# A DLRM tower on one core: one laid list of calls per engine, and widening as two 65-row passes

## The chip, the cores and the metric

The kernel runs on one NeuronCore of a Trainium2 chip. The metric is the device time of one execution in microseconds (us). The engines are TensorE (PE in the profile, PEld its weight loads), VectorE (DVE), ScalarE (ACT), GpSimd (POOL) and SyncE (SP).

## The reference

For each of 512 examples, with all numbers in float32:

```python
e = stack([tbl_k[ids[:, k]] for k in range(26)])     # 26 embedding rows of 64
x = layer_norm(dense @ Wd.T, gd, bd)                 # 1 dense token of 128
y = layer_norm(einsum('bnd,ed->bne', e, Ws), gs, bs)  # each row widened to 128, normed, * gs + bs
y = layer_norm(einsum('bne,pn->bep', y, Wsi), gsi, bsi)  # 26 tables mixed into 32 tokens
T = concat([x, y])                                   # 33 tokens of 128
Z = T @ T.T, lower triangle only                     # 528 products
out = layer_norm(Zflat @ Wl.T, gl, bl), first 384 columns
h = relu([out, dense] @ W_top1 + b_top1); h = relu(h @ W_top2 + b_top2); return h @ W_top3
```

The bias `bs` of the second norm, mixed over the tables, becomes the outer product of `bs` with the column sums of the centred `Wsi`: one constant 128 x 32 matrix, which has to be added to every example's tokens.

## The kernel before

The batch is cut into 4 tiles (`t`) of 128 examples, each in two halves of 64 that lie side by side in the partitions (64 numbers of a row for half 0, 64 for half 1). A tile is cut into 4 chunks (`m`) of 16 examples per half. The rows of a tile are 13 groups of 128 (rows run over examples and tables); chunk 0 brings four new groups and chunks 1 to 3 three each (`PAIRS`).

**GpSimd** gathers: for each group and half one indirect DMA of 128 rows (line 310), 26 a tile, 104 in all. There is one buffer for rows; a gather of tile `t`, chunk `m` waits until `mix_tables(t-1, m+1)` is done (line 306; for chunk 3, until that of chunk 3 is done).

**Per chunk**, the work goes back and forth between the engines: PE transposes the rows (`transpose_rows`, line 378), ACT copies them out (`rows_out`, 701), PE multiplies with the quadratic form (`quad_rows`, 387), DVE multiplies and sums (`row_products` 1123, `row_sums` 1131), ACT takes the root (`row_root` 727), DVE inverts and scales the rows (`scale_rows` 1138, 1140), PE mixes the tables (`mix_tables` 396), ACT copies the mixture to `mix` (`mix_move` 706), PE widens it from 64 to 128 (`widen` 409), ACT squares (`square` 749), DVE sums (`token_variance` 1147), ACT roots (755), DVE inverts and writes the tokens (`make_tokens` 1161), PE multiplies each example's tokens with each other (`token_products` 432), and ACT copies the result (`gram_move` 733).

**The bias `bs`.** Before each `widen`, ACT writes the constant matrix into the two PSUM banks of `p_y` (`seed_tokens`, line 720, one write of 128x512 for each half), and `widen` adds to it: four matmuls of 64 rows and 256 columns, alternately on partitions 0 to 63 and 64 to 127. Only the last chunk, (3, 3), does it otherwise: `mix_last` and `ws_last` have a 65th row, with the column sums in the one and `bs` in the other, and `widen_last` (422) is one matmul of 65 rows and 512 columns for each half. `mix_move_last` (711) copies 64 partitions at a time for it.

**Per tile**, after its fourth chunk: `features` (a stream transpose of DVE, 1170), `pair_features` (1179), `turn_features` (PE transposes, 444 to 448), `features_out`, four blocks of `interact` (459, 461), `interactions_out`, squares, `sum_squares` (1184), `feature_variance` (469), `feature_root`, `invert_deviation` (1189), `top1` (476), `scale_first_layer`, `first_layer`, `relu1`, `top2` (486), `relu2`, `top3` (554), `outputs`. For the last tile functions of their own (`turn_last_features` to `last_outputs`, lines 493 to 548 on PE) cut this chain finer; `top2(2)` and `top3(2)` of tile 2 stand between them.

**What sets the order.** Each engine runs its own list in order; semaphores alone tie them. For tiles 0 and 1 the lists come out of `step(t, m)`, a fixed pattern with the chunk before, the second and the third before, with set-up work put between the steps; for tiles 2 and 3 they are written out call by call. Set-up work is: means and projections (`make_proj`), `dense_token`, `dense_share`, `selectors`, `pair_sums`, `extra_weights` (352), `top_bias`, `turn_bias`, `scale_pairs`, `scale_top`, `add_bias`. SP issues the loads in order; the top layers' weights wait for the rows of the first chunk (line 284).

## Time and profile before

| | |
|---|---|
| three executions, median (lowest to highest) | 176.59 us (175.39 to 176.62) |
| the profiled execution, its own time | 175.36 us |
| span of the profiled execution | 173.6 us |
| mean granted clock of PE | 0.951 |
| busy: PE, PEld, DVE, ACT, POOL | 146.9, 116.9, 116.1, 96.4, 101.3 us |

The span is the time between the first and the last instruction of the profile; the execution's own time has some 1.8 us more around it. Busy shares are averages over stages with different limits. A line is a line of the kernel before; a tile is named as in the program.

### The profile page before, as it was taken

The page shows a single profiled execution, that of the slowest core. Times are in us where ns is not written, and L with a number is a line of the kernel's source. Part 1 is how long each engine was busy: PE and PEld are TensorE (multiplying, and loading weights), DVE is VectorE, ACT ScalarE, POOL GpSimd, SP SyncE. Part 2 cuts the span into 40 slices and gives each one's busy share as a digit, 9 for nine tenths or more (in the row PEclk, how much of TensorE's full clock was granted, in tenths as well). Part 3 has the DMA queues.
Part 4 walks back from the last instruction along what each step waited for, and adds up shares of the span by engine and source line. Part 5 has one row for each costly group of instructions (what it writes and reads, how often), then busy time and mean ns, then how long its engine had stood idle before and what let it go on. Part 6 is the DMA issues. An engine that isn't in the chain of part 4 may idle for free.

```text
span 173.6 us, 4665 instructions
## 1 busy us (share of the span) xinstructions
PE 146.9 (85%) x1868; PEld 116.9 (67%) x1868; DVE 116.1 (67%) x228; ACT 96.4 (56%) x217; POOL 101.3 (58%) x109
## 2 busy tenths in 40 slices
PE   0799859879589976682999999979899999998994
PEld 1444355559185754652989978769788777878992
DVE  1289897666837888946069989646789866663450
ACT  3024127666538588783549578674766778432141
POOL 3777777777777777777777777777777100000000
PEclk9999987997969999996599999999999999999999
DMA  5993811111111111111111111111111000000000
...
DMA packets 5276, 8.48 MB, mean 49 GB/s; under 512 B 1891, under 2 KB 2277, under 8 KB 5126
## 3 DMA queue, kind: packets, MB, share of 16 engines
...
q1 hardware_dynamic: 1926, 4.76, 8.2%
...
## 4 chain that ended last, share of the span: by engine, by line
POOL 57%; issue 19%; PE 17%; DMA 2%; DVE 2%; ACT 1%; POOLq 1%; DVEq 0%; ACTq 0%
POOL rows L310 57%; PE p_a L459 2%; PE p_q L527 2%; PE p_mix L396 2%; DMA rows<-in_table,idx 1%; PE p_y L512 1%; PE p_b L486 1%; PE p_rt L545 1%; DMA ids_sb<-in_ids 1%; PE p_g L432 1%; DVE zb L1170 1%; POOLq L69 1%; PE p_a L554 1%; PE p_y L409 1%; PE p_a L461 1%
## 5 line engine op out<-in xcount | busy, mean ns | idle before, releaser
L310 POOL DMA_INDIRECT rows<-in_table,idx x104 | 100.7, 968 | 31.7 <-issue 31.4
L1147 DVE TENSOR_REDUCE y_var<-sq 128x16 f32<-128x512 f32 x32 | 20.6, 678 | 8.9 <-ACT sq L749 8.6
L396 PE MATMUL p_mix<-proj,rows 128*128 128x192 f32 (+4 forms) x128 | 24.2, 341 | 0.0
L396 PEld LDWEIGHTS p_mix<-proj,rows 128*128 128x128 f32 x128 | 22.5, 220 | 0.7 <-DVE rows L1140 0.6
L378 PE MATMUL p_rt<-setup_a_sb,rows 128*128 128x128 f32 x52 | 9.9, 308 | 14.2 <-DMA rows<-in_table,idx 14.2
L409 PE MATMUL p_y<-mix,ws_g 64*128 64x256 f32 x120 | 19.5, 413 | 1.8 <-ACT p_y L720 1.6
L749 ACT ACTIVATE sq<-p_y 128x512 f32<-128x512 f32 x30 | 16.5, 591 | 6.4 <-PE p_y L409 6.4
L1161 DVE TENSOR_TENSOR tok<-p_y,y_inv 128x512 f32<-128x512 f32 x30 | 19.6, 685 | 0.4
L378 PEld LDWEIGHTS p_rt<-setup_a_sb,rows 128*128 128x128 f32 x52 | 6.2, 154 | 20.1 <-issue 19.4
L720 ACT ACTIVATE p_y<-seed 128x512 f32<-128x512 f32 x30 | 17.4, 599 | 2.0 <-DVE tok L1161 1.9
L387 PE MATMUL p_q<-quad,rows_t 128*128 128x128 f32 x104 | 15.9, 295 | 0.6 <-ACT rows_t L701 0.6
L701 ACT ACTIVATE rows_t<-p_rt 128x384 f32<-128x384 f32 (+1 forms) x16 | 8.3, 516 | 14.4 <-PE p_rt L378 14.4
L1123 DVE TENSOR_TENSOR prod<-p_q,rows 128x384 f32<-128x384 f32 (+1 forms) x16 | 9.4, 585 | 9.8 <-PE p_q L387 9.8
L409 PEld LDWEIGHTS p_y<-mix,ws_g 64*128 64x128 f32 x120 | 12.2, 193 | 5.0 <-issue 1.8
L387 PEld LDWEIGHTS p_q<-quad,rows_t 128*128 128x128 f32 x104 | 14.4, 209 | 1.6 <-ACT rows_t L701 0.8
L432 PE MATMUL p_g<-tok 128*32 128x34 f32 x1024 | 14.1, 202 | 0.9 <-DVE tok L1161 0.5
L432 PEld LDWEIGHTS p_g<-tok 128*32 128x32 f32 x1024 | 11.5, 112 | 3.8 <-issue 1.2
L459 PE MATMUL p_a<-zt,wp 128*128 128x128 f32 x96 | 13.3, 281 | 0.6 <-ACT wp L772 0.6
L459 PEld LDWEIGHTS p_a<-zt,wp 128*128 128x128 f32 x96 | 12.0, 194 | 1.6 <-ACT zt L796 0.9
L706 ACT ACTIVATE mix<-p_mix 128x512 f32<-128x512 f32 x15 | 8.9, 591 | 7.4 <-PE p_mix L396 7.3
L1154 DVE RECIPROCAL y_inv<-y_std 128x32 f32<-128x32 f32 x16 | 5.6, 348 | 8.8 <-ACT y_std L755 8.3
L733 ACT ACTIVATE grams<-p_g 128x272 f32<-128x272 f32 x16 | 10.2, 637 | 2.1 <-PE p_g L432 2.0
...
## 6 DMA issues: line engine op xcount, KB each, us to landing
rows<-in_table,idx POOLq DMA_INDIRECT x104
...
```

Source lines behind the costliest of these rows:

```text
L310: pool.indirect_dma_start(out=rows[:, g, half, :], out_offset=None, in_=table, in_offset=bass.IndirectOffsetOnAxis(ap=idx[:, t, c:c + 1], ...
L378: mm = pe.transpose(p_rt[:, i * P:(i + 1) * P], rows[:, g, :, :].rearrange("p h d -> p (h d)"), ident)
L387: mm = pe.matmul(p_q[:, i * P:(i + 1) * P], rows_t[:, i, :], quad[:, :], start=True, stop=True)
L396: mm = pe.matmul(p_mix[:, lo:hi], rows[:, g, :, :].rearrange("p h d -> p (h d)"), proj[:, g, j0:j1, :], start=(i == 0), stop=(i == len(NEE ...
L409: mm = pe.matmul(y_half(t, m, half)[:, lo:lo + COLS // 2], ws_g[d, :], mix[d, lo:lo + COLS // 2], start=False, stop=True, skip_group_check ...
L432: mm = pe.matmul(p_g[32 * j:32 * j + 32, s * GRAM:(s + 1) * GRAM], tok[:, m % 2, b, 2:GRAM], tok[:, m % 2, b, :], start=True, stop=True)
L459: pe.matmul(to[:, o * P:(o + 1) * P], wp[:, c, o * P:(o + 1) * P], zt[:, c, :], start=(c == 0), stop=False)
L720: act.activation(y_half(t, m, half).rearrange("p (b q) -> p b q", q=PROJ), seed[:, :].unsqueeze(1).broadcast_to([P, EX, PROJ]), ACT.Copy). ...
L733: act.activation(grams[:, :, m * SLOTS:(m + 1) * SLOTS].rearrange("p c s -> p s c"), p_g[:, 0:SLOTS * GRAM].rearrange("p (s c) -> p s c", ...
L749: act.activation(sq[:, half * COLS:(half + 1) * COLS], y_half(t, m, half), ACT.Square, scale=float(PROJ) ** -0.5).then_inc(y_squared, 1)
L1147: dve.tensor_reduce(y_var[:, half * EX:(half + 1) * EX], sq[:, half * COLS:(half + 1) * COLS].rearrange("p (b q) -> p b q", q=PROJ), AX.X, ...
L1161: dve.tensor_tensor(tok[:, m % 2, b, 2:GRAM], y_half(t, m, half).rearrange("p (b q) -> p b q", q=PROJ), y_inv[:, b].unsqueeze(2).broadcast ...
```

## The change

The functions `step` go. Each engine has one list of calls for all four tiles and the set-up. All chunks are widened as the last one was: `mix` and `ws_g` get a 65th row, `mix_move` copies half by half, `seed_tokens` and the tensors for the last chunk go, and `bs` comes in the set-up block A (128 more columns) instead of by its own transfer. The conditions that stood between the steps move into the functions that need them. The core of the diff:

```diff
@@ -147,9 +146,7 @@
         q_var = sb("q_var", [P, 4, 2])
         q_std = sb("q_std", [P, 4, 2])
         q_inv = sb("q_inv", [P, 4, 2])
-        mix = sb("mix", [P, COLS])
-        ws_last = sb("ws_last", [D_SP + 1, E])
-        mix_last = sb("mix_last", [D_SP + 1, 2, EX, PROJ])
+        mix = sb("mix", [D_SP + 1, 2, EX, PROJ])
...
@@ -390,7 +381,9 @@
             def mix_tables(t, m):
 
                 pe.wait_ge(rows_scaled, n(t, m))
-                free_after(pe, mix_out, n(t, m) - 1)
+                if (t, m) == (0, 1):
+                    pe.wait_ge(proj_ready, 2)
+                free_after(pe, mix_out, 2 * n(t, m) - 2)
                 for i, g in enumerate(NEEDS[m]):
                     lo, hi, j0, j1 = chunk_cols(g, m)
                     mm = pe.matmul(p_mix[:, lo:hi], rows[:, g, :, :].rearrange("p h d -> p (h d)"),
@@ -398,34 +391,25 @@
                                    skip_group_check=True)
                 mm.then_inc(mix_done, 1)
 
-            def widen(t, m):
-
-                pe.wait_ge(mix_out, n(t, m))
-                for piece in range(2):
-                    for half in range(2):
-                        if piece == 0:
-                            pe.wait_ge(y_seeded, 2 * n(t, m) - 1 + half)
-                        d, lo = slice(half * D_SP, (half + 1) * D_SP), piece * COLS // 2
-                        mm = pe.matmul(y_half(t, m, half)[:, lo:lo + COLS // 2], ws_g[d, :],
-                                       mix[d, lo:lo + COLS // 2], start=False, stop=True, skip_group_check=True)
-                        if piece == 1:
-                            mm.then_inc(y_done, 1)
-
-            def widen_last(halves=range(2)):
-
-                t, m = TILES - 1, CHUNKS - 1
-                pe.wait_ge(bs_in, 16)
-                pe.wait_ge(last_ready, 1)
+            def widen(t, m, halves=range(2)):
+
+                if (t, m) == (0, 0):
+                    pe.wait_ge(dense_out, 2)
                 for half in halves:
-                    pe.wait_ge(mix_last_out, half + 1)
-                    pe.wait_ge(prod_done, n(t, m))
-                    pe.matmul(y_half(t, m, half), ws_last[:, :], mix_last[:, half, :, :].rearrange("p b q -> p (b q)"),
+                    pe.wait_ge(mix_out, 2 * n(t, m) - 1 + half)
+                    if (t, m) == (TILES - 1, CHUNKS - 1):
+                        pe.wait_ge(prod_done, n(t, m))
+                    else:
+                        free_after(pe, tok_made, 2 * n(t, m) - 3 + half)
+                    pe.matmul(y_half(t, m, half), ws_g[:, :], mix[:, half, :, :].rearrange("p b q -> p (b q)"),
                               start=True, stop=True).then_inc(y_done, 1)
 
             def token_products(t, m):
 
                 pe.wait_ge(tok_made, 2 * n(t, m))
                 pe.wait_ge(x_put, n(t, m))
+                if (t, m) == (0, 0):
+                    pe.wait_ge(dense_out, 3)
                 free_after(pe, gram_out, n(t, m) - 1)
                 for b in range(2 * EX):
                     j, s = b % 4, (EX // 4) * (b // EX) + b % EX // 4
@@ -439,6 +423,7 @@
                 pe.wait_ge(zb_made, t + 1)
                 if t == 0:
                     pe.wait_ge(wf_ready, 1)
+                    pe.wait_ge(x_ready, TILES)
                 if to is p_a:
                     free_after(pe, out_put, t)
                 pe.transpose(to_b[0:EXTRA, 0:P], zb[:, 0:EXTRA], ident)
@@ -471,6 +456,8 @@
             def top1(t, blocks=range(HT)):
                 to, _, zc, _ = places(t)
                 pe.wait_ge(zc_out, t + 1)
+                if t == 0:
+                    pe.wait_ge(top_ready, 3)
                 for h in blocks:
                     for k in range(3):
                         mm = pe.matmul(to[:, h * P:(h + 1) * P], w1[:, k, h * P:(h + 1) * P], zc[:, k, :],
@@ -481,6 +468,8 @@
             def top2(t, blocks=range(H2 // P)):
                 _, to_b, _, h1 = places(t)
                 pe.wait_ge(h1_out, t + 1)
+                if t == 0:
+                    pe.wait_ge(w2_in, 32)
                 for o in blocks:
                     for k in range(HT):
                         mm = pe.matmul(to_b[:, o * P:(o + 1) * P], w2[:, k, o * P:(o + 1) * P], h1[:, k, :],
...
             dense_share(0)
             pe.wait_ge(a_in, 16)
             pe.wait_ge(quad_ready, 1)
-            pe.wait_ge(seed_ready, 2)
+            pe.wait_ge(bs_ready, 1)
             pe.wait_ge(proj_ready, 1)
             dense_share(1)
-            step(0, 0)
+            dense_share(2)
+            transpose_rows(0, 0)
+            quad_rows(0, 0)
             dense_share(3)
-            pe.wait_ge(dense_out, 2)
-            step(0, 1)
             top_bias()
-            pe.wait_ge(proj_ready, 2)
-            step(0, 2)
+            transpose_rows(0, 1)
             turn_bias()
-            step(0, 3)
-            extra_weights([0, 1])
-            step(1, 0)
-            extra_weights([2, 3])
-            step(1, 1)
-            step(1, 2)
-            pe.wait_ge(x_ready, TILES)
-            step(1, 3)
-            pe.wait_ge(top_ready, 3)
-            pe.wait_ge(w2_in, 32)
+            quad_rows(0, 1)
+            mix_tables(0, 0)
+            extra_weights([0])
+            extra_weights([1])
+            transpose_rows(0, 2)
+            widen(0, 0)
+            quad_rows(0, 2)
+            mix_tables(0, 1)
+            extra_weights([2])
+            extra_weights([3])
+            mix_tables(0, 2)
+            transpose_rows(0, 3)
+            widen(0, 1, [0])
+            quad_rows(0, 3)
+            token_products(0, 0)
+            widen(0, 1, [1])
+            mix_tables(0, 3)
+            widen(0, 2)
+            transpose_rows(1, 0)
+            token_products(0, 1)
+            quad_rows(1, 0)
+            widen(0, 3, [0])
+            transpose_rows(1, 1)
+            widen(0, 3, [1])
+            quad_rows(1, 1)
+            mix_tables(1, 0)
+            token_products(0, 2)
+            widen(1, 0)
+            mix_tables(1, 1)
+            transpose_rows(1, 2)
+            token_products(0, 3)
+            quad_rows(1, 2)
+            token_products(1, 0)
+            widen(1, 1)
+            turn_features(0)
+            transpose_rows(1, 3)
+            interact(0, [0])
+            mix_tables(1, 2)
+            token_products(1, 1)
+            quad_rows(1, 3)
+            widen(1, 2)
+            interact(0, [1, 2])
+            mix_tables(1, 3)
...
             widen(2, 3)
             quad_rows(3, 0)
-            interact(1, [1, 2, 3])
+            feature_variance(1)
+            top1(1, [0, 1, 2, 3])
             transpose_rows(3, 1)
+            mix_tables(3, 0)
             quad_rows(3, 1)
-            mix_tables(3, 0)
+            widen(3, 0)
+            top2(1)
+            mix_tables(3, 1)
+            top3(1)
+            transpose_rows(3, 2)
             token_products(2, 3)
-            feature_variance(1)
-            widen(3, 0)
-            top1(1, [0, 1, 2, 3])
-            transpose_rows(3, 2)
-            mix_tables(3, 1)
             quad_rows(3, 2)
+            widen(3, 1)
             token_products(3, 0)
-            widen(3, 1)
-            top2(1)
+            mix_tables(3, 2)
             transpose_rows(3, 3)
-            top3(1)
-            mix_tables(3, 2)
+            turn_features(2)
             quad_rows(3, 3)
-            turn_features(2)
             token_products(3, 1)
             widen(3, 2)
+            interact(2, [0])
             mix_tables(3, 3)
-            interact(2, [0])
-            widen_last()
-            interact(2, [1, 2])
+            interact(2, [1])
+            widen(3, 3)
+            interact(2, [2])
             token_products(3, 2)
             interact(2, [3])
             token_products(3, 3)
@@ -667,20 +670,19 @@
             last_interact(0)
             last_interact(1)
             last_interact(2)
+            last_variance(0)
             last_interact(3)
-            last_top1(0, [0, 1])
-            last_variance(0)
-            last_top1(0, [2, 3])
-            last_top1(1)
             last_variance(1)
             last_variance(2)
+            last_top1(0)
             last_variance(3)
+            last_top1(1)
             last_top1(2)
             last_top2_bias()
             top2(2)
             last_top2(0)
+            top3(2)
             last_top2(1)
-            top3(2)
             top3(3)
...
-            def mix_move(t, m):
+            def mix_move(t, m, halves=range(2)):
                 act.wait_ge(mix_done, n(t, m))
-                free_after(act, y_done, 2 * n(t, m) - 2)
-                act.activation(mix[:, :], p_mix[:, :], ACT.Copy).then_inc(mix_out, 1)
-
-            def mix_move_last(halves=range(2)):
-                act.wait_ge(mix_done, n(TILES - 1, CHUNKS - 1))
                 for half in halves:
-                    act.activation(mix_last[0:D_SP, half, :, :].rearrange("p b q -> p (b q)"),
-                                   p_mix[half * D_SP:(half + 1) * D_SP, :], ACT.Copy).then_inc(mix_last_out, 1)
-
-            def seed_tokens(t, m, halves=range(2)):
-
-                if t == 0 and m == 0:
-                    act.wait_ge(seed_ready, 1)
-                for half in halves:
-                    free_after(act, tok_made, 2 * n(t, m) - 3 + half)
-                    act.activation(y_half(t, m, half).rearrange("p (b q) -> p b q", q=PROJ),
-                                   seed[:, :].unsqueeze(1).broadcast_to([P, EX, PROJ]), ACT.Copy).then_inc(y_seeded, 1)
+                    free_after(act, y_done, 2 * n(t, m) - 3 + half)
+                    act.activation(mix[0:D_SP, half, :, :].rearrange("p b q -> p (b q)"),
+                                   p_mix[half * D_SP:(half + 1) * D_SP, :], ACT.Copy).then_inc(mix_out, 1)
 
...
             dense_move(0)
             dense_move(1)
-            step(0, 0)
-            step(0, 1, lambda: dense_move(3))
+            put_dense_token(0, 0)
+            put_dense_token(0, 1)
+            dense_move(2)
+            rows_out(0, 0)
+            dense_move(3)
             bias_move()
-            step(0, 2, lambda: scale_top(0), lambda: scale_top(1))
-            step(0, 3, lambda: scale_top(2), lambda: add_bias(0))
-            step(1, 0, lambda: add_bias(1))
-            step(1, 1, lambda: scale_pairs(0), lambda: scale_pairs(1))
-            step(1, 2, centre_extra, lambda: scale_pairs(2))
-            step(1, 3, lambda: scale_pairs(3), lambda: [add_bias(2), add_bias(3)])
+            row_root(0, 0)
+            rows_out(0, 1)
+            scale_top(0)
+            scale_top(1)
+            scale_top(2)
+            add_bias(0)
+            mix_move(0, 0, [0])
+            add_bias(1)
+            mix_move(0, 0, [1])
+            rows_out(0, 2)
+            row_root(0, 1)
+            square(0, 0, [0])
+            add_bias(2)
+            square(0, 0, [1])
+            row_root(0, 2)
...
-            relu1(1)
+            put_dense_token(3, 1)
             square(3, 1)
+            row_root(3, 2)
+            put_dense_token(3, 2)
             gram_move(3, 0)
-            row_root(3, 2)
-            relu2(1)
             token_root(3, 1)
-            outputs(1)
+            mix_move(3, 2, [0])
             rows_out(3, 3)
-            mix_move(3, 2)
-            put_dense_token(3, 1)
-            seed_tokens(3, 2)
+            mix_move(3, 2, [1])
+            features_out(2)
+            put_dense_token(3, 3)
+            gram_move(3, 1)
             row_root(3, 3)
-            features_out(2)
             square(3, 2)
-            mix_move_last()
             token_root(3, 2)
-            put_dense_token(3, 2)
-            square(3, 3, [0])
-            put_dense_token(3, 3)
-            square(3, 3, [1])
-            gram_move(3, 1)
+            mix_move(3, 3)
+            square(3, 3)
             token_root(3, 3)
             gram_move(3, 2)
             interactions_out(2)
@@ -1005,8 +1026,8 @@
             last_relu1(0)
             last_relu1(1)
             relu2(2)
+            outputs(2)
             last_relu2()
-            outputs(2)
...
 
+            dve.tensor_copy(ws_g[D_SP:D_SP + 1, :], bs_row)
             dve.wait_ge(col_sums, 1)
-            dve.tensor_scalar(seed[:, :], p_q[:, 0:PROJ], bs, None, ALU.mult).then_inc(seed_ready, 1)
             for half in range(2):
-                i = dve.tensor_copy(mix_last[D_SP:D_SP + 1, half, :, :],
+                i = dve.tensor_copy(mix[D_SP:D_SP + 1, half, :, :],
                                     p_q[D_SP:D_SP + 1, 0:PROJ].unsqueeze(1).broadcast_to([1, EX, PROJ]))
-            i.then_inc(seed_ready, 1)
+            i.then_inc(bs_ready, 1)
 
             def dense_token(t):
...
             dve.wait_ge(b_in, 16)
-            selectors()
             dense_token(0)
             dense_token(1)
-            step(0, 0)
             make_proj(LAST_OF[0] + 1, GROUPS)
+            selectors()
             dense_token(2)
-            step(0, 1, lambda: pair_sums([0]))
-            step(0, 2, finish_bias)
-            step(0, 3, lambda: pair_sums([1, 2, 3]))
-            step(1, 0, lambda: dense_token(3))
-            step(1, 1, extra_sums)
-            copy_last_weights()
-            step(1, 2)
-            step(1, 3)
-            dve.wait_ge(share_ready, HT)
+            dense_token(3)
+            row_products(0, 0)
+            row_sums(0, 0)
+            pair_sums([0])
+            scale_rows(0, 0)
+            finish_bias()
+            pair_sums([1])
+            row_products(0, 1)
+            pair_sums([2])
+            row_sums(0, 1)
+            pair_sums([3])
+            scale_rows(0, 1)
...
             features(2)
+            row_sums(3, 2)
             token_variance(3, 1, [0])
-            row_sums(3, 2)
+            scale_rows(3, 2)
             token_variance(3, 1, [1])
-            scale_rows(3, 2)
+            pair_features(2)
             invert_token_deviation(3, 1)
-            pair_features(2)
             make_tokens(3, 1)
             row_products(3, 3)
             row_sums(3, 3)
             scale_rows(3, 3)
             token_variance(3, 2)
             invert_token_deviation(3, 2)
-            make_tokens(3, 2, [0])
+            make_tokens(3, 2)
             token_variance(3, 3)
-            make_tokens(3, 2, [1])
             invert_token_deviation(3, 3)
             make_tokens(3, 3)
             sum_squares(2)
             features(3)
             pair_features(3)
+            invert_deviation(2)
             last_features_out()
-            invert_deviation(2)
+            scale_first_layer(2)
+            first_layer(2)
             last_interactions_out(1)
             last_interactions_out(2)
             last_interactions_out(3)
-            scale_first_layer(2)
-            first_layer(2)
```

## Rows read from the trace of the kernel before

**Rows 1.** The page, chain that ended last, its shares by engine:
```profile
POOL 57%; issue 19%; PE 17%; DMA 2%; DVE 2%; ACT 1%; POOLq 1%; DVEq 0%; ACTq 0%
```

**Rows 2.** The page, groups by line (busy us, mean ns, idle before):
```profile
L310 POOL DMA_INDIRECT rows<-in_table,idx x104 | 100.7, 968 | 31.7 <-issue 31.4
...
L409 PE MATMUL p_y<-mix,ws_g 64*128 64x256 f32 x120 | 19.5, 413 | 1.8 <-ACT p_y L720 1.6
...
L720 ACT ACTIVATE p_y<-seed 128x512 f32<-128x512 f32 x30 | 17.4, 599 | 2.0 <-DVE tok L1161 1.9
```

**Rows 3.** Timeline of GpSimd, first gather of tile 1 (start, length, idle before):
```profile
36.91 0.94 POOL L310 DMA_INDIRECT rows<-in_table,idx  x1 [0.30 <-issue]
```

**Rows 4.** Chain of waits from 134 us to the end (start, length, what):
```profile
134.41 2.42 DMA rows<-in_table,idx
...
137.49 0.53 PE p_a L554 x4
138.02 1.29 PE p_mix L396 x8
139.31 0.67 PE p_q L387 x6
...
140.98 0.70 PE p_g L432 x57
141.68 1.06 PE p_y L409 x8
...
145.20 0.86 PE p_rt L422 x2
...
150.94 0.24 PE p_a L461 x2
...
153.48 1.31 DVE zb L1170
...
155.53 0.30 PE p_rt L496
...
166.24 1.98 PE p_b L486 x16
...
171.71 0.28 DVE y_sb L1244
```

**Rows 5.** Timeline of TensorE, the transposes behind the last landing:
```profile
136.97 0.52 PE L378 MATMUL p_rt<-setup_a_sb,rows 128*128 128x128 f32 x3 [0.33 <-DMA rows<-in_table,idx]
```

**Rows 6.** Timeline of VectorE in the last tile:
```profile
141.75 0.56 DVE L1140 TENSOR_TENSOR rows<-rows,q_inv 128x384 f32<-128x384 f32 x1
...
149.97 0.68 DVE L1161 TENSOR_TENSOR tok<-p_q,y_inv 128x512 f32<-128x512 f32 x1
```

**Rows 7.** Timeline of TensorE, transposes that waited for a landing:
```profile
38.30 0.88 PE L378 MATMUL p_rt<-setup_a_sb,rows 128*128 128x128 f32 x3 [1.14 <-DMA rows<-in_table,idx]
...
70.84 0.52 PE L378 MATMUL p_rt<-setup_a_sb,rows 128*128 128x128 f32 x3 [1.97 <-DMA rows<-in_table,idx]
...
81.24 1.09 PE L378 MATMUL p_rt<-setup_a_sb,rows 128*128 128x128 f32 x4 [3.23 <-DMA rows<-in_table,idx]
...
103.86 0.52 PE L378 MATMUL p_rt<-setup_a_sb,rows 128*128 128x128 f32 x3 [0.31 <-DMA rows<-in_table,idx]
```

**Rows 8.** Busy time by window (PE, PEld, DVE, ACT, POOL), PE's granted clock, DMA:
```profile
38.50:41.50 3.00, 3.00 (x13) 3.00 (x13) 1.58 (x4) 0.86 (x3) 2.39 (x3) 0.50 0.15 33
...
79.50:86.00 6.50, 4.76 (x78) 4.39 (x79) 2.39 (x5) 1.79 (x4) 4.80 (x6) 0.50 0.15 28
```

**Rows 9.** Timeline of VectorE in the set-up:
```profile
13.64 0.16 DVE L1077 TENSOR_TENSOR small<-setup_b_sb 128x4 f32<-128x4 f32 x1
...
16.88 0.93 DVE L1070 RECIPROCAL xt<-x_std 128x128 f32<-128x128 f32 x1
...
20.00 0.68 DVE L1123 TENSOR_TENSOR prod<-p_q,rows 128x512 f32<-128x512 f32 x1
...
22.61 1.95 DVE L1052 TENSOR_TENSOR proj<-setup_a_sb 128x1728 f32<-128x1728 f32 x1
```

368 lines of the change are left out of this document (201 added, 167 removed).

## The prediction

> **What bounds the kernel now.** I read the chain of waits first: 57% of the span is one GpSimd line, the gathers [rows 1]. The groups by line then say how it runs: 104 gathers of 968 ns with 31.7 us of idle between them, of which 31.4 us is issue [rows 2]. No gather ever waited for the mixing matmul that frees its buffer, so the stream is back to back, about 1.25 us each. The gather that opens tile 1 starts at 36.91 [rows 3]; the last one is issued at 134.41 and has landed at 136.83 [rows 4]. Nothing on PE, ACT or DVE can bring this moment forward; it can only be put off.
>
> From there the chain is PE almost without a break up to the store of the output at 171.71 [rows 4]. PE was waiting for this landing, by 0.33 us [rows 5], so it brought no backlog of its own, but what its list holds behind the last transpose is then paid pass by pass. Two questions follow: what does the new list leave behind the last landing, and does PE still arrive there in time?
>
> **The change, part by part, at the end.** Before, `transpose_rows(3, 3)` is followed by `top3(1)` (0.53) and `mix_tables(3, 2)` (1.29) [rows 4]. The new list has both ahead of it: 1.82 us leave the tail. The rest of the list behind it holds the same passes in a slightly other order (the feature transposes go ahead of the quadratic pass, `interact(2, [1])` ahead of the last widening).
>
> `widen(3, 2)` becomes two 65-row passes. As four 64-row pieces it took 1.06 [rows 4]. The last chunk already has the new form: 0.86 for its first half, the second alike [rows 4], so 1.73 a chunk, 0.67 more. Net, PE's list behind the landing is 1.82 - 0.67 = 1.15 us shorter. The halves of the old form start at partitions 0 and 64 and run beside each other: a piece is 413 ns long by itself [rows 2], and eight of them took 1.06. The Trainium skill ("TensorE: Matmul & The Clock Gate", "Part 3: Packing small matmuls") says that matmuls on different row groups run at the same time, and that a short contraction alone takes as long as a full one; this speaks against the change. Taken as full overlap it would make the joined form cost twice 1.06 and put the end 0.4 us later than my sum; the row of the 65-row pass decides for 0.67.
>
> Now the waits. `interact(2, [3])` ended at 151.18 [rows 4]; it now ends at 150.03. The last widening ended at 146.93; less 1.15, plus one quarter of `interact` (1.11) that now stands before it, 146.89. The last tokens were ready at 150.65 [rows 6], 3.72 after that pass, some of it spent behind a token write of chunk (3, 2) that now comes earlier; so 150.3 to 150.6. `token_products(3, 3)` thus waits 0.3 to 0.6 where it was PE-bound. From its place at 151.18 PE needed 4.35 to the last feature transposes at 155.53 [rows 4], an estimated 4.0 of it passes; so PE gets there at about 154.4. The other road there is `interact`'s end, copy, squares, `sum_squares`, stream transpose, `pair_features`, the same 4.35 us, which now begin at 150.03: 154.4 too. Against 155.53 that is **1.1 us earlier**. `invert_deviation(2)`, now ahead of `last_features_out`, fits in DVE's wait for those transposes. Behind them the last stage has the same passes on a PE without gaps; swapping variances, `last_top1` and `top3(2)` moves no sum: 0, between 0.5 lost and 0.3 won.
>
> **Does PE arrive in time?** Widening costs 15 x 0.67 = 10 us more PE. Its cover is PE's waits for landings, so I check the tightest stretch, from the landing at 70.84 to that at 103.86 [rows 7]. Ahead of the transpose at its end the new list has also done `top2(0)` (1.98), `top3(0)` (0.53), the feature transposes (139.98 to 140.98, 1.0) and a mix (1.29), 4.8 us [rows 4]. At its start it was ahead by a feature transpose and a token product (1.0 + 0.70). So it must place 3.1 us more, and 2.7 us for four widenings: 5.8. There is room: PE idled 3.23 and 0.31 there [rows 7], and from 79.5 to 86 it ran at clock 0.50, 1.2 GHz, where 4.76 us of busy time [rows 8] are 2.4 at full. Together 5.9, just enough. The wait of 3.23 is filled by the new list, so I expect that fall of the clock to go. The next three stretches, six or eight gathers of 1.25 long, ask by the same durations an estimated 9.9 of 10, 6.4 of 7.5 and 7.7 of 7.5 us: a slip made early is caught up in the second.
>
> In the last one the cover is thin. Chunk (3, 2) lands six gathers before the last, at 129.4. Transposes, `token_products(2, 3)` and the quadratic pass follow to about 131.5, two passes of PE's top layers delaying the first by 0.3. Its rows are ready 2.3 us later where DVE is free (139.98 to 142.31 [rows 4, 6]); here the stream transpose of `features(2)`, 1.31 [rows 4], and a half of `token_variance(3, 1)` stand between, so 135.4, and mixing ends at 136.7. The transpose starts at 136.97. **Margin 0.3 us**; past it the saving shrinks one for one.
>
> **ScalarE and VectorE.** ScalarE loses 30 bias writes, 17.4 us at 599 ns [rows 2]; its 15 copies of the mixture become 30 of half the partitions, 15 more of at most a bias write's length, 9.0: 8.4 us less. It is not the bound, so 0 in itself; where its copies release a waiting PE it helps up to 0.3. DVE loses a seed and a weight copy: 0, covered by set-up waits. A row of the set-up block grows by 128 columns, one small transfer goes: 0, between -0.1 and +0.3 on the first landings. The gathers do not move; but their mean of 968 ns is over the usual 0.94, 2.9 us of stretch in all, and a different neighbourhood can move that by half a microsecond either way.
>
> **The new lists at the start.** DVE's first row product goes behind the projections, the selectors and all four dense tokens. From 13.64: selectors 3.24, two tokens 3.12 twice, projections 1.95, so 25.1 instead of 20.00; product to scaled rows 2.7 (20.00 to 22.70, behind which the projections began), and one pair sum over 512 columns, taken at the product's 0.68 [rows 9]: 28.4. PE then does mix 1.29, `extra_weights` 0 and 1 (taken as two 512-column passes of 0.86), transposes 0.52, widening 1.73, quadratic pass 0.67, mix (0, 1) 1.29: ready at 35.6. The gather at 36.91 waits for that mix, as before, and can take it up to 36.6 without stopping. Cost 0, slack 1.0.
>
> **The sum.** Profiled span 173.6 less 1.1 is 172.5; 175.36 less 1.1 is 174.3. This execution stands with the lowest shown (175.39), the other two are at 176.6; the middle of these four is 176.0. Less 1.1: **174.9 us**.
>
> **Rivals.**
> 1. *More than that* (0.17): the tokens are not late, PE stays the bound and the tail is 1.5 shorter, and runs at the upper level of the spread no longer occur. 173.2 to 174.2. For it: ScalarE has 8.4 us less; PE is ahead of its old list by one chunk.
> 2. *No saving* (0.12): PE or DVE brings 1 to 1.5 us of delay to the last landing, the margin being 0.3. 176.0.
> 3. *The gather stream stalls at tile 1* (0.13, the one that ends slower): `mix_tables(0, 1)` is later than 36.6. It decides once the set-up lists slip by over 1.0 us. The price goes one to one through 78 gathers to the end. PE now pauses while DVE works off its set-up; at 38.30 a pause of 1.14 [rows 7] was followed by three microseconds at clock 0.50 [rows 8], which here costs 1.5 and leaves a stall of 0.5; as long a spell as 6.5 us costs 3.2 and stalls 2.2; with two microseconds more from late lists 4.2, and 178.0. Against it: DVE's sum has no wait in it that I can name.
> 4. *The clock falls at the last landing* (0.08): PE waits some 1.5 us for the scaled rows of (3, 2) just before. 1.5 to 2.4 lost, 1.1 won: 176.4 to 177.3. Against: 103.86 and 136.97 came after short waits with no fall.
>
> The forecast itself has 0.50. A measurement tells about 1% (1.8 us) from no change. The forecast gives 174.3 or 175.5 by the level of the runs, 1.3% or 0.6% below 176.59: of its 0.50, 0.20 counts as faster. Faster 0.20 + 0.17 = 0.37; slower takes most of rivals 3 and 4, 0.17; within 1%, 0.46. Range 173.2 to 178.0: rival 1 at its low end, rival 3 up to the price worked out; beyond it lie only longer stalls.
>
> **What would show it.** Right: no gather waits on a mix; the last landing near 136.8; PE's transpose waits for it; `turn_last_features` at 154.4; 65-row passes of 0.86; the fall of the clock near 80 gone. Wrong: a GpSimd idle before the 27th gather over 0.3; PE arriving late at the last transpose; a clock of 0.50 behind 134; the last stage longer than 18.1 us (155.53 to the end).

## The result, and the profile after

| | before | changed |
|---|---|---|
| median of all executions beside each other | 176.45 us (175.39 to 176.62, n = 4) | 178.59 us (178.40 to 179.46, n = 4) |
| profiled execution: own time, span | 175.36, 173.6 us | 178.68, 176.8 us |
| mean granted clock of PE in it | 0.951 | 0.952 |

The ratio is 1.015 [1.0119, 1.0182]: the change makes the kernel slower by 1.5%. Forecast were 174.9 us and 173.2 to 178.0.

The page of the changed kernel, the counterpart of [rows 1, 2]. First busy time, then the granted clock in 40 slices of 4.4 us, the chain by engine, and three groups of instructions (line, engine, operation, shapes, count; busy and mean ns of one; idle before them and its releaser):

```profile
PE 155.0 (88%) x1808; PEld 113.5 (64%) x1808; DVE 116.1 (66%) x227; ACT 91.5 (52%) x202; POOL 102.7 (58%) x109
...
PEclk9999999999657659999999999999999999999999
...
PE 65%; POOL 12%; issue 9%; DVE 7%; ACT 3%; DMA 2%; ACTq 0%; DVEq 0%
...
L300 POOL DMA_INDIRECT rows<-in_table,idx x104 | 102.1, 982 | 31.7 <-issue 31.4
L404 PE MATMUL p_y<-mix,ws_g 65*128 65x512 f32 x60 | 33.0, 660 | 2.0 <-DVE tok L1177 2.0
```

No gather waited for a mix (idle is issue, as before), so the stream of gathers is still the frame. But the chain has left it: 57% of it was GpSimd's line before, now PE has 65% and GpSimd 12%. PE is 88% busy, and its clock is down in slices 11 to 15, 44 to 66 us, and nowhere else.

The ends of both streams, GpSimd's timeline and then PE's (start, duration, engine, line, operation, tiles, count, idle before), the counterparts of [rows 4, 5]:

```profile
135.92 0.94 POOL L300 DMA_INDIRECT rows<-in_table,idx  x1 [0.30 <-issue]
```

```profile
140.13 1.36 PE L389 MATMUL p_mix<-proj,rows 128*128 128x96 f32 x8 [1.17 <-DVE rows L1156]
141.33 0.49 PE L369 MATMUL p_rt<-setup_a_sb,rows 128*128 128x128 f32 x3
...
154.67 0.77 PE L416 MATMUL p_g<-tok 128*32 128x34 f32 x64 [0.35 <-DVE tok L1177]
...
158.68 0.30 PE L485 MATMUL p_rt<-setup_a_sb,zb 128*66 128x128 f32 x1
```

The span is cut at two points, the last landing and the last row transposes, and the 3.2 us fall into three terms:

| | before | changed | |
|---|---|---|---|
| last landing (last gather's start + 2.42, the row of before) | 136.83 | 138.34 | +1.5 |
| PE's last row transposes behind it | 0.1 | 3.0 | +2.9 |
| from these transposes to the end of the span | 36.63 | 35.47 | -1.2 |

The last term is the saving of 1.1 that was forecast, to within the 0.1 us to which the spans are rounded. The two others had been put at nothing. The table also says what to look for: why gathers come late, and since when PE is late. PE's lateness behind the landing that each of its 16 row transposes needs, in order of the chunks (us):

| | tile 0 | tile 1 | tile 2 | tile 3 |
|---|---|---|---|---|
| before | 1.3 1.1 0.7 0.2 | 0.2 1.8 0.2 0.2 | 0.2 2.4 3.2 0.2 | 0.2 0.4 1.0 0.1 |
| changed | 2.9 1.9 0.2 0.5 | 3.9 2.0 4.2 3.3 | 4.5 5.5 5.0 4.2 | 4.2 2.7 3.6 3.0 |

Before, PE slips by up to 3.2 us and makes up each slip. Changed, it starts late, has caught up at the third and fourth transposes (the fourth at 39.65), and from the fifth on is never again less than 2.0 late. Between these two stands this, in PE's timeline:

```profile
42.48 1.13 PE L404 MATMUL p_y<-mix,ws_g 65*128 65x512 f32 x2
47.56 2.61 PE L389 MATMUL p_mix<-proj,rows 128*128 128x64 f32 x8 [3.96 <-DVE rows L1156]
49.96 3.62 PE L404 MATMUL p_y<-mix,ws_g 65*128 65x512 f32 x4
...
58.10 1.36 PE L404 MATMUL p_y<-mix,ws_g 65*128 65x512 f32 x2 [1.49 <-DVE tok L1177]
```

PE stands still for 3.96 us ahead of `mix_tables(0, 3)`, and behind it the same passes take nearly twice as long: 3.62 for the widening of one chunk (its two 65-row passes, which stand as four records in this view), where the same widening takes 1.98 at 144.12. Who is late is read on ScalarE and VectorE:

```profile
42.33 0.55 DVE L1147 TENSOR_REDUCE q_var<-prod 128x6 f32<-128x384 f32 x1
45.54 1.28 DVE L1163 TENSOR_REDUCE y_var<-sq 128x16 f32<-128x512 f32 x2 [2.66 <-ACT sq L738]
46.73 0.18 DVE L1154 RECIPROCAL q_inv<-q_std 128x6 f32<-128x6 f32 x1
46.95 0.56 DVE L1156 TENSOR_TENSOR rows<-rows,q_inv 128x384 f32<-128x384 f32 x1
```

```profile
42.96 0.26 ACT L731 ACTIVATE tok<-xt 128x32 f32<-128x32 f32 x1 [0.86 <-PE p_g L416]
43.12 0.57 ACT L709 ACTIVATE mix<-p_mix 64x512 f32<-64x512 f32 x1
43.60 0.67 ACT L755 ACTIVATE wf<-p_b,small 66x512 f32<-66x512 f32 x1
44.29 0.59 ACT L709 ACTIVATE mix<-p_mix 64x512 f32<-64x512 f32 x1
44.91 1.09 ACT L738 ACTIVATE sq<-p_y 128x512 f32<-128x512 f32 x2
45.88 0.30 ACT L716 ACTIVATE q_std<-q_var,first_sb 128x6 f32<-128x6 f32 x1
```

The row sums are ready at 42.9. The root of them, `row_root(0, 3)`, starts at 45.88, because the laid list has it behind `put_dense_token(0, 2)`, the two copies of the mixture with `centre_extra` between them, and `square(0, 1)`. VectorE then does a token variance first. Five pieces of work, none of them large, stand ahead of the one that PE waits for.

The view by windows shows what follows (stretch, its length, busy time of each engine, granted clock, DMA share, GB/s):

```profile
44.00:47.50 3.50, 0.00 (x0) 0.00 (x0) 1.93 (x5) 2.98 (x7) 2.58 (x4) 0.66 0.13 23
47.50:58.00 10.50, 9.06 (x88) 6.30 (x88) 4.46 (x10) 3.74 (x8) 8.06 (x9) 0.62 0.15 30
59.00:66.00 7.00, 7.00 (x84) 5.57 (x82) 4.70 (x10) 2.72 (x6) 5.28 (x6) 0.53 0.15 28
66.00:140.00 74.00, 70.08 (x1035) 54.26 (x1025) 54.17 (x98) 46.15 (x107) 53.99 (x56) 1.00 0.15 28
```

The clock goes to its lower level, 1.2 GHz, during the standstill and is mostly there up to 66: 0.50 from 45.1 to 55.4 and again from 58.8 to 65.6, full between them. From then on it is full, and PE is busy 70.08 of 74 us: it carries the delay to the end since it has little to make it up with. Of its 3.9 us of idle, 1.17 are the wait ahead of `mix_tables(3, 2)` (140.13), which is for VectorE's scaled rows. Before, PE idled about 9.6 of the 71 us from 66 to 137.

The Trainium skill says ("TensorE: Matmul & The Clock Gate", "What's actually happening") that the slow clock is the default and PE's activity lifts it. That a standstill brings the clock down agrees with the trace. How long it stays down is read from this trace: PE is busy 7.00 of 7.00 us from 59 to 66, and the clock is still at 0.53 there.

### The profile page after: what moved, and what is told of

Read it like the earlier page. It is cut to its first block, busy times and chain, and to the rows that moved or that the text cites. A ratio compares the mean times of both kernels' runs of the same rounds, so it can differ in the third digit from the quotient of the medians.

```text
span 176.8 us, 4555 instructions
## 1 busy us (share of the span) xinstructions
PE 155.0 (88%) x1808; PEld 113.5 (64%) x1808; DVE 116.1 (66%) x227; ACT 91.5 (52%) x202; POOL 102.7 (58%) x109
## 4 chain that ended last, share of the span: by engine, by line
PE 65%; POOL 12%; issue 9%; DVE 7%; ACT 3%; DMA 2%; ACTq 0%; DVEq 0%
PE p_y L404 16%; POOL rows L300 11%; PE p_mix L389 11%; PE p_a L444 6%; PE p_q L378 6%; PE p_g L416 6%; PE p_b L475 3%; PE p_rt L369 3%; PE p_a L446 2%; PE p_q L516 2%; DMA rows<-in_table,idx 1%; PE p_y L501 1%; PE p_rt L534 1%; DMA ids_sb<-in_ids 1%; DVE rows L1156 1%
## 5 line engine op out<-in xcount | busy, mean ns | idle before, releaser
L300 POOL DMA_INDIRECT rows<-in_table,idx x104 | 102.1, 982 | 31.7 <-issue 31.4
L404 PE MATMUL p_y<-mix,ws_g 65*128 65x512 f32 x60 | 33.0, 660 | 2.0 <-DVE tok L1177 2.0
L1163 DVE TENSOR_REDUCE y_var<-sq 128x16 f32<-128x512 f32 x32 | 21.7, 683 | 16.6 <-ACT sq L738 16.5
L389 PE MATMUL p_mix<-proj,rows 128*128 128x192 f32 (+4 forms) x128 | 23.1, 328 | 5.7 <-DVE rows L1156 5.7
L709 ACT ACTIVATE mix<-p_mix 64x512 f32<-64x512 f32 x32 | 18.9, 590 | 15.4 <-PE p_mix L389 10.1
L389 PEld LDWEIGHTS p_mix<-proj,rows 128*128 128x128 f32 x128 | 21.1, 208 | 8.4 <-DVE rows L1156 7.5
L738 ACT ACTIVATE sq<-p_y 128x512 f32<-128x512 f32 x30 | 17.9, 600 | 8.5 <-PE p_y L404 7.9
L404 PEld LDWEIGHTS p_y<-mix,ws_g 65*128 65x128 f32 x60 | 10.6, 204 | 8.4 <-issue 5.9
L444 PE MATMUL p_a<-zt,wp 128*128 128x128 f32 x96 | 12.9, 277 | 0.5 <-ACT zt L785 0.5
L1156 DVE TENSOR_TENSOR rows<-rows,q_inv 128x384 f32<-128x384 f32 (+1 forms) x16 | 9.5, 591 | 0.5
L1147 DVE TENSOR_REDUCE q_var<-prod 128x6 f32<-128x384 f32 (+1 forms) x16 | 9.2, 575 | 0.3
```

The source lines that it names most:

```text
L300: pool.indirect_dma_start(out=rows[:, g, half, :], out_offset=None, in_=table, in_offset=bass.IndirectOffsetOnAxis(ap=idx[:, t, c:c + 1], ...
L389: mm = pe.matmul(p_mix[:, lo:hi], rows[:, g, :, :].rearrange("p h d -> p (h d)"), proj[:, g, j0:j1, :], start=(i == 0), stop=(i == len(NEE ...
L404: pe.matmul(y_half(t, m, half), ws_g[:, :], mix[:, half, :, :].rearrange("p b q -> p (b q)"), start=True, stop=True).then_inc(y_done, 1)
L444: pe.matmul(to[:, o * P:(o + 1) * P], wp[:, c, o * P:(o + 1) * P], zt[:, c, :], start=(c == 0), stop=False)
L709: act.activation(mix[0:D_SP, half, :, :].rearrange("p b q -> p (b q)"), p_mix[half * D_SP:(half + 1) * D_SP, :], ACT.Copy).then_inc(mix_ou ...
L738: act.activation(sq[:, half * COLS:(half + 1) * COLS], y_half(t, m, half), ACT.Square, scale=float(PROJ) ** -0.5).then_inc(y_squared, 1)
```

## The experiments

Each time is a median with its range and the number of executions; the ratio is to the kernel before on the same chip, whose medians were 176.2 to 177.0 us. Late is PE's lateness at the last transposes in the profiled execution.

| run | time, us | ratio [95%] | late |
|---|---|---|---|
| changed kernel | 178.59 (178.40 to 179.46, 4) | 1.015 [1.0119, 1.0182] | 3.0 |
| e1 old lists, 65-row passes | 179.16 (178.61 to 179.53, 4) | 1.0128 [1.0043, 1.0213] | 0.9 |
| e2 new lists, old widening | 190.75 (189.81 to 192.21, 4) | 1.0774 [1.0671, 1.0876] | 7.8 |
| e3 root early | 176.60 (175.34 to 178.78, 10) | 0.9987 [0.9941, 1.0033] | 2.7 |
| e4 wait filled | 177.10 (174.88 to 178.59, 4) | none | 0.5 |
| e5 root early, filled | 176.61 (175.11 to 177.14, 10) | 1.0012 [0.9969, 1.0055] | 1.7 |
| e6 the same, projections split | 174.06 (173.60 to 174.49, 4) | 0.9870 [0.9786, 0.9954] | 0.1 |
| e7 half the widening | 174.96 (173.00 to 176.47, 10) | 0.9897 [0.9852, 0.9942] | 1.2 |
| e8 projections split | 176.16 (1) | none | 3.0 |
| e12 the same, timed | 176.87 (175.93 to 178.29, 10) | 1.0033 [1.0004, 1.0062] | 3.0 |
| e10 root early, split | 176.92 (175.55 to 177.95, 10) | 1.0034 [1.0000, 1.0069] | 3.0 |
| e9 before, split | 175.67 (174.53 to 177.13, 10) | 0.9966 [0.9932, 0.9999] | 0.1 |
| e11 old lists, 65 rows, split | 178.06 (176.76 to 178.90, 10) | 1.0096 [1.0065, 1.0127] | 2.3 |
| e13 = e6 again | 174.05 (173.72 to 176.48, 12) | 0.9886 [0.9861, 0.9912] | 0.2 |
| e14 filled, split, root not early | 174.03 (173.61 to 176.76, 10) | 0.9901 [0.9863, 0.9940] | 0.2 |
| e15 before, split, filled | 175.31 (174.08 to 176.51, 10) | 0.9951 [0.9915, 0.9988] | 0.1 |
| e16 e14, half the widening | 174.88 (173.73 to 175.94, 4) | 0.9873 [0.9802, 0.9945] | 1.5 |

### Which half of the change is it? (e1, e2)

e1 puts the 65-row passes into the old lists; e2 puts the old widening into the new lists.

```diff
 (e1, old lists)
-            seed_tokens(t, m)
-            widen_last()
+            widen(3, 3)
 (e2, new lists: seed_tokens ahead of each chunk's squares)
+            seed_tokens(t, m)
```

> The call lists of the kernel before (step for tiles 0 and 1, its written list for 2 and 3), with the bias writes taken out and all chunks widened as two 65-row passes. Theory W (the 65-row passes are PE work for which tiles 1 to 3 have no cover, 0.67 us each): 15 of them, those of the tile 2 and 3 (7 or 8) uncovered, so 4 to 6 us over the kernel before, 180 to 182. Theory S (the slower time comes from the new lists' stall before mix_tables(0, 3) and the clock that falls behind it): the old lists have no such stall, so no more than 1 us over before, 176 to 177.5. Theory G (the gathers themselves are stretched by what DVE does at the start): gathers end as in before, at 135.4.

> The new lists, but widening as before the change: 128-partition mixture, ScalarE's bias writes put ahead of the squares of their chunk, four 64-row pieces on PE. Theory W: 0.67 us less PE for 15 chunks, so PE catches up with the landings in tiles 2 and 3 although the stall in tile 0 stays: at or under before, 174 to 176.5. Theory S: the stall and the clock are still there, so 178 or more; the bias writes may add waits of ScalarE to it.

e1 lands between the ranges of its theories (177.5 and 180). It is as slow as the changed kernel, so the wider passes cost something without the new lists. Its span of 177.6 us is 4.0 over that of before: the last landing comes 2.2 later (139.06), PE is 0.7 later behind it (0.9 against 0.1), and the stretch behind the last transposes is 1.1 longer (37.7 against 36.6). e2 decides nothing. The place that I gave the seeds made a new stall: 8.8 us of gathers waiting on mixes and 12.9 us of PE waiting for seeds, in its groups by line:

```profile
L310 POOL DMA_INDIRECT rows<-in_table,idx x104 | 101.4, 975 | 39.8 <-issue 30.8 <-PE p_mix L398 8.8 <-POOL idx L297 0.3
...
L413 PE MATMUL p_y<-mix,ws_g 64*128 64x256 f32 x120 | 24.3, 452 | 14.3 <-ACT p_y L739 12.9 <-ACT mix L725 1.4
```

### Is it the wait for the rows, or the clock behind it? (e3, e4, e5)

e3 takes away what makes PE wait; e4 leaves the wait and gives PE something to do in it, small matmuls whose result nobody reads (fillers below); e5 does both.

```diff
 (e3, ScalarE)
             scale_pairs(3)
+            row_root(0, 3)
             put_dense_token(0, 2)
...
             square(0, 1)
-            row_root(0, 3)
 (e3, VectorE)
+            scale_rows(0, 3)
             token_variance(0, 1)
-            scale_rows(0, 3)
 (e4, PE)
+            for _ in range(16):
+                pe.matmul(p_rt[:, 384:512], ones[:, :], ones[:, :],
+                          start=True, stop=True, skip_group_check=True)
             mix_tables(0, 3)
```

> The changed kernel with row_root(0, 3) moved up on ScalarE to behind scale_pairs(3), and scale_rows(0, 3) on DVE ahead of token_variance(0, 1): the scaled rows that mix_tables(0, 3) waited 3.96 us for come about 3 us earlier. Theory S: PE's lateness at the landings (4.5 us at the last of tile 1, 3.0 at the last of tile 3) shrinks by up to 3 us, 176 to 177.5. Theory W: PE is behind for the sum of its work, the lateness comes back by tile 3, within 0.7 of 178.6. The next thing late would be the tokens of (0, 1), which widen(0, 2) waits for.

> The changed kernel with 16 extra 128x128 matmuls into an unused bank ahead of mix_tables(0, 3), some 3.6 us of PE work in the wait of 3.96 us, so that PE does not stand still there. The wait stays. If the fall of the clock to 0.50 between 46 and 66 us is what sets PE back (theory S, its clock part, 5 to 6 us of lost PE time), the clock stays at 1.00 and the time falls to 176 to 177.5. If the wait itself or the sum of work counts, it is within 0.7 of 178.6.

> The changed kernel with both remedies: the root and the scaling of (0, 3) moved up as in e3_root_early, and extra matmuls in PE's waits of tile 0 (6 ahead of mix_tables(0, 3), 8 ahead of widen(0, 2), 6 ahead of widen(0, 3)). If stall and clock in tile 0 are what holds the new lists back (theory S), PE waits for the landings again from tile 1 on, the last transposes start within 0.5 us of their landing near 137.8, and with the tail of 35.5 us that all runs of the new lists had the time is 174 to 175.5, without a second level at 178. If the 65-row passes alone keep PE behind (theory W): 177 or more.

PE's timeline of e3:

```profile
45.34 1.39 PE L389 MATMUL p_mix<-proj,rows 128*128 128x64 f32 x8 [1.51 <-ACT mix L709]
48.74 2.05 PE L404 MATMUL p_y<-mix,ws_g 65*128 65x512 f32 x2 [2.01 <-DVE tok L1177]
```

and its granted clock by slices on the page:

```profile
PEclk9999999999755889999999999999999699999999
```

The early root shortened the wait to 1.51, and the rest came back one pass later as 2.01, since the tokens of (0, 1) are not made sooner. 3.52 us of standstill in place of 3.96, and the same fall of the clock. e3 is faster than the changed kernel by about 1.6%, but its executions spread with their mean clock (0.96 to 0.97: 175.3 to 176.8 us; 0.952: 177.8 to 178.8), so the wait alone is not the price. The median lies in the range that was expected for a shorter wait, but not for the reason given: PE is 2.7 late at the end where the lateness was to shrink. e4 falls in two as well: at a mean clock of 0.98 to 0.99 it takes 174.88 and 175.65, at 0.971 it takes 178.55 and 178.59. With the wait untouched and filled, the two executions with the higher clock are 3 us faster than the changed kernel. In the profiled one of them (175.65) the clock is full up to 54.8 and at 0.51 from there to 61.7, behind a later wait of 1.47. e5 missed its range (174 to 175.5 was expected, 176.61 measured): its page has the dip again, later, in the slices from 57 to 66, behind a wait of 1.62 for a landing. Fillers in three places don't hold the clock everywhere.

### How much do the passes themselves cost? (e7, e11, e16)

e7 is the changed kernel with 256 instead of 512 columns in the passes of tiles 1 to 3, which leaves out the second half of those tokens. e11 is e1 with the split projections of below, to be held against e9, which is the kernel before with them.

```diff
+                    cols = slice(0, COLS // 2 if t else COLS)
```

> The changed kernel, but in tiles 1 to 3 each widening pass writes only the first 256 of its 512 columns (the second half of those tokens is left out): 0.86 us less PE per chunk, a little less than the old form cost, with every wait, order and ScalarE and DVE instruction the same, and tile 0 untouched with its stall. Theory W: PE makes up its lateness by tile 3, 174.5 to 176. Theory S: PE catches up as well, if later, but the clock must first come back; 175.5 to 177. If neither is right and DVE or ScalarE sets the pace: 178 or more.

> The old lists with 65-row passes (as e1_old_lists_65), projection write in three parts. Against e9_before_split this is the price of the 65-row passes by themselves, with the large hold-up of a gather gone from both. Theory W: 2 to 4 us over e9_before_split. If it is under 1 us, then the 2.1 us of e1_old_lists_65 over before were gathers and clock rather than widening.

> The kernel before with the projection write in three parts. Its own gathers lost 0.62 and 0.09 us under that write, so theory G gives 0.5 to 1.2 us less than the kernel before, about 175.3. PE waits for the last landing there, so the gain shows at the end. If what was gained in the new lists was more than that write, nothing here: within 0.3 of before.

e7 has the same dip (its clock reads `755879` where e3's reads `755889`) but ends 3.6 us earlier than the changed kernel: with 10 us less to do, PE makes up more than half of the delay (1.2 late in place of 3.0). Some 0.85 of the 3.6 is no catching up, as the halved passes also shorten the stretch behind the last transposes (34.7 against 35.5). e11 against e9: 178.06 - 175.67 = 2.4 us for 65-row passes in the old lists, by two kernels that differ in the widening alone. The same transposes in both, from PE's timelines, e9's first:

```profile
136.72 0.52 PE L378 MATMUL p_rt<-setup_a_sb,rows 128*128 128x128 f32 x3 [0.31 <-DMA rows<-in_table,idx]
```

```profile
139.19 0.49 PE L375 MATMUL p_rt<-setup_a_sb,rows 128*128 128x128 f32 x3
```

e9 waits for the last landing, e11 comes 2.3 late. e9's clock falls too (0.91 over 80 to 100), but PE has room: 33.99 us busy of the 37 before the last landing, where e11 is busy 36.05:

```profile
100.00:137.00 37.00, 33.99 (x557) 29.70 (x555) 27.95 (x52) 25.79 (x61) 26.80 (x28) 1.00 0.15 28
```

```profile
100.00:137.00 37.00, 36.05 (x531) 29.30 (x530) 27.70 (x50) 22.46 (x51) 27.36 (x28) 1.00 0.14 28
```

Two things in this difference are not PE's missing slack. The clock was down longer in e11's profile (0.83 over 80 to 100, e9's 0.91), which the runs do not separate from the wider passes. And 1.1 us of it stand behind the last transposes (37.6 against 36.6), where nothing covers PE: the old lists have `widen(3, 2)` there, and the next mix starts 1.07 behind its start in e9 and 1.82 in e11; the rest is a wait of 0.39 for ScalarE ahead of `top3(1)`. The 1.1 of e1 is made up alike.

```profile
141.36 1.13 PE L409 MATMUL p_y<-mix,ws_g 64*128 64x256 f32 x8
142.43 1.41 PE L396 MATMUL p_mix<-proj,rows 128*128 128x64 f32 x8
```

```profile
144.27 1.98 PE L410 MATMUL p_y<-mix,ws_g 65*128 65x512 f32 x4
146.09 1.31 PE L395 MATMUL p_mix<-proj,rows 128*128 128x64 f32 x8
```

### Why do the gathers come late? (e8, e12)

In the changed kernel one gather takes 2.07 us in place of 0.94. GpSimd's timeline, and VectorE's of the same time:

```profile
13.98 0.94 POOL L300 DMA_INDIRECT rows<-in_table,idx  x1 [0.30 <-issue]
...
17.73 2.07 POOL L300 DMA_INDIRECT rows<-in_table,idx  x1 [0.30 <-issue]
```

```profile
13.89 0.95 DVE L1091 RECIPROCAL xt<-x_std 128x128 f32<-128x128 f32 x1 [0.53 <-ACT x_std L697]
...
17.03 1.95 DVE L1073 TENSOR_TENSOR proj<-setup_a_sb 128x1728 f32<-128x1728 f32 x1
```

It began under the one long instruction that writes the projections, which ended at 18.98, and was done 0.82 us behind it, at 19.80. Over all 104 gathers the time above 0.94 each is 4.3 us (102.1 busy), 2.9 before (100.7). That is 1.4 of the 1.5 us by which the last landing moved; the stream also began 0.1 later. e8 cuts the instruction in three:

```diff
-            make_proj(LAST_OF[0] + 1, GROUPS)
+            make_proj(4, 7)
+            make_proj(7, 10)
+            make_proj(10, 13)
 (mix_tables(0, 1) then waits for the fourth of the projection writes)
-                    pe.wait_ge(proj_ready, 2)
+                    pe.wait_ge(proj_ready, 4)
```

> The changed kernel with only the projection write in three parts. Theory G: no gather of 2 us any more, the excess of the first 26 over 0.94 us each falls from 2.5 to under 2.0 us. The time itself hardly moves (within 1 us of 178.6), as PE is late for the landings anyway.

> The changed kernel with only the projection write in three parts, now timed (as e8_split_proj). If the held-up gather shifts all that follows, PE's lateness included, one for one (theory G with an unchanged lateness of 3.0 us), 176 to 177.3 with clock falls as before; if the one look at 176.16 was the lower of two levels, 178 and more appears among the runs.

The stretch in the first 26 gathers went from 2.5 to 1.0 us in e8 and 1.6 in e12, the last landing came at 135.8 in e8 and 137.0 in e12, and the time fell by 1.7 us (178.59 to 176.87), with PE as late as ever, 3.0. The expectation of e8, within 1 us of 178.6 because PE is late anyway, was wrong: the work behind the gathers moves with them. This is the first term of the sum, and the second stands beside it unchanged. e9 says that the old lists gain 0.3% by it.

### Both causes together (e6, e10, e13, e14, e15, e16)

e6 and e13 have the early root, the fillers of e5 (6, 8 and 6 in three places) and the split; e10 is without the fillers; e14 has fillers (16 at the old place and 6 later) and the split but not the early root. e15 adds 14 fillers to e9 ahead of `transpose_rows(2, 0)`. e16 is e14 with 256 columns in the passes of chunks (1, 0) to (3, 1), leaving out the second half of those tokens.

> e5_early_filled, and DVE's projection write of 1728 columns (1.95 us) as three of 576. In every trace so far a gather longer than 1.0 us began while DVE ran an operation whose operands all lie in SBUF, and the longest (2.07 us, 1.13 more than usual) began under this write. Theory G (such an operation holds up a gather that begins under it until it ends, and the stream never makes it up): the excess of the first 26 gathers falls from 2.3 to 2.9 us to under 2.0, and where PE waits for the landings again the end comes earlier by as much, 0.5 to 1 us under e5. Rival: the stretch comes from the loads in flight at that time, no difference.

> The changed kernel with the root and scaling of (0, 3) moved up and the projection write in three, but without the extra matmuls. If the clock's fall in tile 0 counts beside the wait (theory S, clock part), PE still stands idle some 2 us for the tokens of (0, 1), the clock falls and the runs are above e6_early_filled_split's 174.1, at 174.5 to 176. If the extra matmuls did nothing, 174.1 within 0.5.

> The same kernel as e6_early_filled_split, for a firmer interval. If the clock is held and the gather freed, 173.6 to 174.5 again, 1.0 to 1.4% under the kernel before, with a mean granted clock of 0.99 to 1.00 in nearly all executions. If those four runs were lucky ones, a second level at 176 to 177 with a clock of 0.98 or less shows up, as in e5_early_filled.

> The changed kernel with the split write and extra matmuls (16 ahead of mix_tables(0, 3), 6 ahead of widen(0, 3)), with the root and scaling of (0, 3) where the new lists have them, so that the wait stays. If the fall of the clock is the price of that wait and not the wait itself, 174 to 175; if PE's standing still for 4 us counts by itself, 175.5 to 177.

> The old lists and the old widening with the split write (as e9_before_split) and 14 extra matmuls in PE's wait of 3.2 us ahead of transpose_rows(2, 0), behind which the clock fell to 0.50 for 6.5 us. PE caught up with the landings there by the end of tile 2 (late by 0.2 us at its last landing), so holding the clock should change the end by under 0.5 us, 175.2 to 175.8. If a fall of the clock costs the time it takes wherever it is, 173 to 174.5.

> e14_filled_split_not_early (the new lists, extra matmuls in two waits, split write) with only the first 256 of 512 columns written by the widening passes of chunks (1, 0) to (3, 1) (the second half of their tokens is left out), 0.86 us less PE for each of 10 chunks; those behind the last landing are whole. If the new lists cover the 65-row passes once the clock is held, PE already waits for the last landing and the time stays at 174.0 within 0.6. If the passes keep PE behind even then (theory W), 1 to 2 us less.

e12 and e14 differ by the fillers alone: 176.87 and 174.03, 2.8 us, and PE's lateness at the four transposes of tile 1 goes from 4.1, 3.1, 3.9 and 3.2 to 1.7, 0.2, 0.1 and 0.2. Both have the same late rows. PE's timeline of e12, then of e14:

```profile
46.72 2.61 PE L389 MATMUL p_mix<-proj,rows 128*128 128x64 f32 x8 [3.66 <-DVE rows L1156]
49.12 3.62 PE L404 MATMUL p_y<-mix,ws_g 65*128 65x512 f32 x4
```

```profile
42.78 3.74 PE L576 MATMUL p_rt<-ones 128*128 128x128 f32 x32
46.86 1.41 PE L389 MATMUL p_mix<-proj,rows 128*128 128x64 f32 x8 [0.35 <-DVE rows L1160]
...
136.56 0.52 PE L369 MATMUL p_rt<-setup_a_sb,rows 128*128 128x128 f32 x3
```

The mix starts at the same moment (46.72 and 46.86), and takes half the time. In the view by windows the stretch from 48 to 58 is at 0.57 in e12:

```profile
48.00:58.00 10.00, 8.66 (x85) 5.80 (x83) 3.28 (x7) 3.74 (x8) 7.56 (x9) 0.57 0.16 29
```

and in e14 that stretch and the next are at the clock's upper level, 2.4 GHz:

```profile
48.00:58.00 10.00, 9.05 (x111) 6.21 (x110) 5.88 (x12) 5.49 (x12) 7.58 (x8) 1.00 0.14 27
59.00:66.00 7.00, 5.46 (x147) 4.02 (x147) 5.55 (x12) 5.91 (x13) 5.17 (x7) 1.00 0.12 26
```

So the price is the clock behind the standstill and not the standstill; the early root adds nothing (e13 and e14, whose fillers are also placed a little differently: 174.05 and 174.03), and without fillers it gains nothing either (e10 against e12; for e10, 174.5 to 176 or 174.1 had been expected). e16's median is 0.9 over e14's, outside the 0.6 that was expected. In its profile PE has less to do, and its clock fell in three other places. Its two executions at a mean clock of 1.00 take 173.73 and 174.07, e14's at that clock mostly 173.6 to 174.1: with the clock held, PE's wider passes are covered, as I had taken them to be. e15 against e9 is 0.4 us, within the error. In e15's profile the fall near 80 is gone, but the clock is down in other places (slices 9 to 16), so this pair doesn't price a fall by itself. That PE with slack pays little for one is seen in e9: its clock is down in four stretches, and PE is 0.1 late at the end.

The step from e5 to e6 is larger than the gathers alone, 2.5 us where 0.5 to 1 had been expected. In the profiles the last landing comes 1.3 earlier (137.43 and 136.09), and the lateness goes from 1.7 to 0.1; e6's profile has no fall of the clock. Its wait for the landing near 56 us is 1.06 where e5's was 1.62; that the shorter wait is what kept the clock up is likely, but not shown.

e6, e13 and e14 beat both kernels: e13 (12 executions) takes 1.1% less than before, and 2.5% less than the changed one (174.05 of 178.59).

## Why the prediction was wrong, by its steps

**What held.** The tail is 1.1 to 1.2 us shorter where 1.1 was summed up: the list behind the last transposes, the 0.67 for a chunk, `token_products(3, 3)` waiting 0.35 where 0.3 to 0.6 stood, and a last stage of 18.12 us from the last feature transposes (158.68) against 18.1. The gathers never waited on a mix; `mix_tables(0, 1)` started at 34.53, and rival 3 did not occur. The fall of the clock near 80 us went away, as expected. The wait of rival 4 came (1.17 ahead of `mix_tables(3, 2)`), and the clock stayed full behind it; behind the same wait in e3 (138.61) it fell for 3.4 us.

**What failed first: the start.** "Cost 0, slack 1.0" was worked out for one condition, the gather that waits on `mix_tables(0, 1)`. I worked the lists of PE and DVE through up to 35.6 and stopped there. The next 12 us, where ScalarE's list for chunk (0, 3) was laid in another order, were not worked through, so I had no standstill in the sum. The edit was in the diff, and its five pieces had durations in the profile.

**What failed second: the size of a fall of the clock.** Rival 3 had the mechanism, a pause that is followed by PE at half speed, at the wrong place and through the wrong channel: I priced it only as a stall of the gathers. Its size I took from 38.30, where a pause of 1.14 was followed by three microseconds at 0.50 [rows 7, 8], with 6.5 us as the long case. Here 3.96 were followed by 18.5 us, 47.5 to 66, at 0.62 and 0.53, in two falls.

**What failed third: "Does PE arrive in time?"** The working for 70.84 to 103.86 found room of 5.9 for 5.8 us and took PE to be on time, even ahead, at its start. It was 3.3 late at the eighth transpose. The room was consumed by the widenings; a fall of the clock before that had nothing left to be made up in. The stretch itself was sized well: e14, 0.2 late at its start, is 0.2 late at its end, and the changed kernel goes from 3.3 to 4.2. What stood in the text as "just enough" meant in fact that any slip is carried to the end. Rival 2 is this mechanism, at 1 to 1.5 us where it was 2.9. The margin for `mix_tables(3, 2)` was right in itself: in e14, where PE is not late, it is followed by the last transposes at 136.56, 0.2 behind the landing; I had 136.7.

**What failed fourth: "The gathers do not move"**, with half a microsecond either way. They moved by 1.5 in the profiled executions. I had seen that a different neighbourhood can move the stretch and did not ask which instruction is the largest neighbour: moving the 1.95 us projection write changed what the gather beside it does, 1.56 us before and 2.07 after. That is 0.5 of the 1.5; 0.8 more is in other gathers of the first 26 (their whole stretch is 1.3 before and 2.5 after), which begin under other instructions of the set-up and under `scale_rows`, and 0.1 is the later start of the stream.

Together +1.5 + 2.9 - 1.2 = +3.2 us, which is the difference of the spans.

**What stays open.** How much of e11's 2.4 us over e9 is the clock, and how much the passes, was not separated. Why e1's gathers have 5.0 us of stretch, more than any other run's, is not explained; e11 shows that the split takes part of it. How much the laid lists alone bring was not measured, as e2 failed in the placement of its seeds. And I cannot say why the clock was down longer in two of four executions of e4 than in the others, nor why it fell in some executions of e13 and e14 (0.98, at 176.1 to 176.8 us).
